# Copying the attention accumulators to two spare PSUM banks before the softmax is normalized

## The chip, the cores and the metric

The kernel runs on all 8 cores of one Trainium2 chip. Each core works on 2 of 16 sequences by itself; no data passes between cores. The time is device microseconds of the slowest core, from one launch. The profile is that of one execution, read on the slowest core (core 0). The engines are called PE (TensorE, matmuls), PEld (its weight loads), ACT (ScalarE), DVE (VectorE), POOL (GpSimd) and SP (SyncE).

## The reference

Two pre-norm layers, each an attention block and a feed-forward block with a residual. The change touches only the attention of the second layer, an ordinary softmax attention with 16 heads of 64 on 2,048 tokens:

```python
def _L1_attn_ref(x, wq, bq, wk, bk, wv, bv, wo, bo):
    q = jnp.einsum('bsd,hde->bhse', x, wq) + bq
    k = jnp.einsum('bsd,hde->bhse', x, wk) + bk
    v = jnp.einsum('bsd,hde->bhse', x, wv) + bv
    scores = jax.nn.softmax(jnp.einsum('bhse,bhte->bhst', q, k) * scale, axis=-1)
    att = jnp.einsum('bhst,bhte->bhse', scores, v)
    ...
    return att @ wo.T + bo

x = x + _L0_attn_ref(_layernorm(x), ...)
x = x + _L0_ffn_ref(_layernorm(x), ...)
x = x + _L1_attn_ref(_layernorm(x), ...)
x = x + _L1_ffn_ref(_layernorm(x), ...)
```

## The kernel before

For each sequence the residual stream R stays in SBUF, and four stages follow each other: `emit_l0_attn`, `emit_l0_ffn`, `emit_l1_attn`, `emit_l1_ffn`. There is no scheduler. Every instruction is recorded in program order (`Rec.op`, with the tiles that it reads and writes), each engine executes its own instructions in that order, and a semaphore wait is put in wherever an instruction reads or overwrites what another one wrote or still reads. For PSUM such dependencies go by whole banks of 2 KiB (`SB.k`), of which there are 8.

In `emit_l1_attn` keys and values of all heads are computed first. Then the queries are taken in 4 blocks of 512 (loop `iq`, `NIQ` = 512), and in each block the 16 heads in 8 pairs (loop `p`). One pair goes like this:

- Query projection (line 562): 8 matmuls into bank 0, and DVE adds the bias and writes `qsb` (line 567).
- The loop over 16 tiles of keys (`j`): for both heads (`hh`) the scores of a tile (line 552, banks 0 to 3), the exponential on ACT (line 576) into `pt`, and the probability-value matmul (line 586) into `PO[hh]`, bank 4 or 5. The value tiles have a column of ones behind each head's 64 columns, so that `PO[hh]` has 65 rows: 64 of the unnormalized result, and row 64 the sum Z of the exponentials.
- The tail, for each head in turn: ACT copies row 64 to `zrow` in bf16 (line 594); a matmul with a column of ones spreads it over 64 partitions in `PAux`, bank 6 (line 596); DVE takes its reciprocal into `zbb` (line 601) and multiplies `PO[hh]` with it into `att` (line 603).

After 8 pairs the block's output projection follows (lines 612 and 617, into `POut`, banks 6 and 7), and DVE adds it to R (line 622).

Three tiles lie over others to save room: `zbb` over `qsb`, `zrow` over `_pC`, which holds the probabilities of head 1, and `PAux` over the first output bank:

```python
_pA, _pB, _pC = ctx.sb(NIQ, BF16), ctx.sb(NIQ, BF16), ctx.sb(NIQ, BF16)
ptb = [[_pA, _pB], [_pC, _pC]]
zbb = ctx.A.at(qsb.off, NIQ, BF16)
zrow = ctx.A.at(_pC.off, NIQ, BF16)
PO = [ctx.pbank(4), ctx.pbank(5)]
PAux = ctx.pbank(6)
POut = [ctx.pbank(6), ctx.pbank(7)]
```

So the copy of a Z row waits for head 1's last probability-value matmul, the second broadcast waits until the first reciprocal has read `PAux`, and the next pair's `qsb` waits for both multiplies.

Of the kernel before, what the change touches and what calls it, by code (L numbers as in the profile page):

```python
# [328 lines left out]
class Ctx:  # L329
    def __init__(self, nc, rec, es, sbuf_bytes=212824):  # L330
# [3 lines left out]
        self.A = Arena(nc, es, "AR", sbuf_bytes, "sbuf")  # L334
        self.P = Arena(nc, es, "PS", 16 * 1024, "psum")
        self._uid = 0
# [113 lines left out]
def emit_l1_attn(ctx, R, w, T=2048, D=1024, H=16, DH=64):  # L450
    r = ctx.rec
# [9 lines left out]
    for i_ in range(nt):  # L461
        r.op("gpsimd", lambda g, i_=i_: g.memset(
            vtm[:, i_ * 1040: (i_ + 1) * 1040].rearrange("p (h x) -> p h x", x=65)[:, :, 64:65], 1.0),
            writes=[vtm.k(i_ * 1040, (i_ + 1) * 1040)])
# [19 lines left out]
    for h in range(H):  # L484
# [3 lines left out]
             writes=[wv_sb.K])  # L488
# [8 lines left out]
    for p in range(npair):  # L497
        for icol in range(T // 512):
            pp = pk[icol % 2]
            for c in range(nd):  # L500
# [3 lines left out]
                    start=(c == 0), stop=(c == nd - 1)),  # L504
                    reads=[warn[p].K, ufm.K], writes=[pp.K])
# [3 lines left out]
                reads=[pp.K, bk_cols.k(p, p + 1)], writes=[kfm[p].k(icol * 512, (icol + 1) * 512)])  # L509
    for i in range(nt):  # L510
        for half in range(2):
# [3 lines left out]
                start=True, stop=False),  # L515
                reads=[ctx.ones_row.K, bv_row.K], writes=[pp.K])
            for c in range(nd):
# [3 lines left out]
                    start=False, stop=(c == nd - 1)),  # L521
                    reads=[ufm.K, wv_sb.K], writes=[pp.K])
# [4 lines left out]
                reads=[pp.K], writes=[vtm.k(i * 1040 + half * 520, i * 1040 + half * 520 + 520)])  # L527
# [9 lines left out]
    NIQ = 512  # L537
# [3 lines left out]
    att = ctx.sb(npair * NIQ, BF16)  # L541
    zbb = ctx.A.at(qsb.off, NIQ, BF16)
    zrow = ctx.A.at(_pC.off, NIQ, BF16)
    PS = [[ctx.pbank(0), ctx.pbank(1)], [ctx.pbank(2), ctx.pbank(3)]]
    PO = [ctx.pbank(4), ctx.pbank(5)]
    PQ = [ctx.pbank(0), ctx.pbank(1)]
    PAux = ctx.pbank(6)
    POut = [ctx.pbank(6), ctx.pbank(7)]

    def st_mm(p, hh, j):  # L550
        ps = PS[hh][j % 2]
        r.op("tensor", lambda t, p=p, hh=hh, j=j, ps=ps: t.matmul(  # L552
            ps[:, 0:NIQ], kfm[p][hh * 64:(hh + 1) * 64, j * 128:(j + 1) * 128],
            qsb[hh * 64:(hh + 1) * 64, 0:NIQ],
            start=True, stop=True, tile_position=(hh * 64, 0)),
            reads=[kfm[p].K, qsb.K], writes=[ps.K])

    for iq in range(T // NIQ):
        for p in range(npair):
            pq = PQ[0]  # L560
            for c in range(nd):
                r.op("tensor", lambda t, p=p, c=c, pq=pq, iq=iq: t.matmul(
                    pq[:, 0:NIQ], warn[p][:, c * 128:(c + 1) * 128],
                    ufm[:, c * T + iq * NIQ: c * T + iq * NIQ + NIQ],
                    start=(c == 0), stop=(c == nd - 1)),
                    reads=[warn[p].K, ufm.K], writes=[pq.K])
            r.op("vector", lambda v, p=p, pq=pq: v.tensor_scalar(  # L567
                qsb[:, 0:NIQ], pq[:, 0:NIQ], bq_cols[:, p:p + 1], None, ALU.add),
                reads=[pq.K, bq_cols.k(p, p + 1)], writes=[qsb.K])
            st_mm(p, 0, 0)  # L570
            st_mm(p, 1, 0)
            for j in range(nt):
                for hh in range(2):
                    ps = PS[hh][j % 2]
                    pt = ptb[hh][j % 2]
                    r.op("scalar", lambda s, ps=ps, pt=pt: s.activation(  # L576
                        pt[:, 0:NIQ], ps[:, 0:NIQ], AF.Exp, bias=0.0, scale=0.125),
                        reads=[ps.K], writes=[pt.K])
                if j + 1 < nt:
                    st_mm(p, 0, j + 1)  # L580
                    st_mm(p, 1, j + 1)
                for hh in range(2):
                    h = 2 * p + hh
                    po = PO[hh]
                    pt = ptb[hh][j % 2]
                    r.op("tensor", lambda t, h=h, j=j, po=po, pt=pt: t.matmul(  # L586
                        po[0:65, 0:NIQ], vtm[:, j * 1040 + h * 65: j * 1040 + (h + 1) * 65],
                        pt[:, 0:NIQ], start=(j == 0), stop=(j == nt - 1)),
                        reads=[vtm.K, pt.K], writes=[po.K])
            for hh in range(2):  # L590
                po = PO[hh]
                def _zrow(s, po=po):
                    with ctx.nc.allow_low_precision(reason="Z row staged bf16"):
                        return s.copy(zrow[0:1, 0:NIQ], po[64:65, 0:NIQ])
                r.op("scalar", _zrow, reads=[po.K], writes=[zrow.K])
                r.op("tensor", lambda t: t.matmul(PAux[0:64, 0:NIQ], ctx.ones_row[0:1, 0:64],  # L596
                                                  zrow[0:1, 0:NIQ], start=True, stop=True),
                     reads=[ctx.ones_row.K, zrow.K], writes=[PAux.K])
                def _recip(v):
                    with ctx.nc.allow_low_precision(reason="1/Z stored bf16"):  # L600
                        return v.reciprocal(zbb[0:64, 0:NIQ], PAux[0:64, 0:NIQ])  # L601
                r.op("vector", _recip, reads=[PAux.K], writes=[zbb.K])
                r.op("vector", lambda v, p=p, hh=hh, po=po: v.tensor_tensor(
                    att[hh * 64:(hh + 1) * 64, p * NIQ:(p + 1) * NIQ], po[0:64, 0:NIQ],
                    zbb[0:64, 0:NIQ], ALU.mult),
                    reads=[po.K, zbb.K],
                    writes=[att.k(p * NIQ, (p + 1) * NIQ)])
        for tt in range(NIQ // 128):
            i = iq * (NIQ // 128) + tt
            for dh in range(2):  # L610
                PP = POut[dh]
                r.op("tensor", lambda t, dh=dh, PP=PP: t.matmul(
                    PP[:, 0:512], ctx.ones_row[0:1, 0:128], bo_row[0:1, dh * 512:(dh + 1) * 512],
                    start=True, stop=False),
                    reads=[ctx.ones_row.K, bo_row.K], writes=[PP.K])
                for p in range(npair):
                    r.op("tensor", lambda t, tt=tt, dh=dh, p=p, PP=PP: t.matmul(
                        PP[:, 0:512], att[:, p * NIQ + tt * 128: p * NIQ + (tt + 1) * 128],
                        woT[:, p * 1024 + dh * 512: p * 1024 + dh * 512 + 512],
                        start=False, stop=(p == npair - 1)),  # L620
                        reads=[att.K, woT.K], writes=[PP.K])
                r.op("vector", lambda v, i=i, dh=dh, PP=PP: v.tensor_tensor(
                    R[:, i * 1024 + dh * 512: i * 1024 + dh * 512 + 512],
                    R[:, i * 1024 + dh * 512: i * 1024 + dh * 512 + 512], PP[:, 0:512], ALU.add),
                    reads=[PP.K, R.k(i * 1024 + dh * 512, i * 1024 + dh * 512 + 512)],
                    writes=[R.k(i * 1024 + dh * 512, i * 1024 + dh * 512 + 512)])
# [34 lines left out]
def emit_l0_ffn(ctx, R, w, T=2048, D=1024, H=8, DH=64, E=5):  # L661
# [141 lines left out]
    zts = ctx.sb(E * 128, BF16)  # L803
    PS = [[ctx.pbank(0), ctx.pbank(1)], [ctx.pbank(2), ctx.pbank(3)]]
    PO = [ctx.pbank(4), ctx.pbank(5)]
# [4 lines left out]
    def st_mm(p, hh, j):  # L810
        ps = PS[hh][j % 2]
        r.op("tensor", lambda t, p=p, hh=hh, j=j, ps=ps: t.matmul(  # L812
            ps[:, 0:NIQ], kfm[p][hh * 64:(hh + 1) * 64, j * 128:(j + 1) * 128],
            qsb[hh * 64:(hh + 1) * 64, 0:NIQ],
            start=True, stop=True, tile_position=(hh * 64, 0)),
            reads=[kfm[p].K, qsb.K], writes=[ps.K])

    for iq in range(T // NIQ):
        for p in range(npair):
# [10 lines left out]
            for j in range(nt):  # L830
                for hh in range(2):
                    ps = PS[hh][j % 2]
                    pt = ptb[hh][j % 2]
# [758 lines left out]
```

How the kernel before makes its waits and increments, by code:

```python
            def body(engobj):  # L235
                for o in streams[e]:
                    for (kind, eng2), v in o.waits:
                        engobj.wait_ge(dsem[eng2] if kind == "D" else esem[eng2], v)
                    if o.fn is None:
                        continue
                    inst = o.fn(engobj)
                    if o.dma:
                        inst.then_inc(dsem[e], 16)
                    elif o.marked:
                        inst.then_inc(esem[e], 1)
```

## Time and profile before

| what | value |
|---|---|
| two timed runs | 11,506.18 and 11,665.35 us, median 11,585.77 |
| profiled execution, its own time | 11,344.99 us |
| its span on the slowest core | 11,343.5 us (cores 11,328.2 to 11,343.5) |
| mean granted TensorE clock | 0.749 on core 0, 0.748 to 0.750 on the others |
| second layer's attention behind its keys and values | two stretches, from 2,860 to 3,970 and from 8,560 to 9,645 us |

The profiled execution is faster than the two timed runs by 1.4% and 2.8%. Durations of single instructions come from it. A view of the timeline gives, for each instruction or merged run of like ones, its start, its length, its engine and line, what it writes and reads, and in brackets the idle time of its engine just before it with what ended that. A group by line gives the count, the busy time, the mean duration in ns, and the idle time ahead of these instructions.

### The profile page before, as it was taken

How to read it: one execution, taken by the hardware profiler on the slowest of the kernel's cores; microseconds unless marked ns; L12 is line 12 of the kernel's file. 1: busy time of each engine (PE TensorE's matmuls, PEld its weight loads, DVE VectorE, ACT ScalarE, POOL GpSimd, SP SyncE). 2: the span in 40 equal slices, each digit the busy share in tenths (PEclk: the TensorE clock that was granted, in tenths of full speed). 3: DMA queues.
4: the chain of work that ended last, by engine and by line, in shares of the span. 5: the costliest groups of instructions: out<-in, count | busy, mean ns of one | idle time of the engine just before them, and what ended most of it. 6: DMA issues, size and time to landing. Idle time of an engine off the chain costs nothing.

```text
span 11343.5 us, 100640 instructions; the slowest of 8 cores (11328.2 to 11343.5 us)
## 1 busy us (share of the span) xinstructions
PE 6743.8 (59%) x28142; PEld 2629.4 (23%) x28548; DVE 3972.9 (35%) x10242; ACT 3012.1 (27%) x6372; POOL 254.3 (2%) x410
## 2 busy tenths in 40 slices
PE   3344325544777748888833443255457777488888
PEld 1122112112222213333311221111122222133333
DVE  2443452233222233333424434522332222333334
ACT  1111123422555520111111111233225555201111
POOL 1000000001000000000000000000010000000000
PEclk7566557666888869999965665576668888699999
DMA  3000100003000011222220001000030000112121
GB/s 62 1 1 1 11 2 1 1 0 23 8 1 1 1 18 28 38 31 36 45 61 1 1 1 12 2 1 1 0 23 8 1 1 1 17 29 38 30 38 45
DMA packets 228448, 174.16 MB, mean 15 GB/s; under 512 B 137158, under 2 KB 188360, under 8 KB 227916
## 3 DMA queue, kind: packets, MB, share of 16 engines
q0 software_dynamic: 218688, 134.11, 9.0%
q1 hardware_dynamic: 9228, 33.58, 0.9%
q8 instruction: 257, 4.21, 0.1%
q14 instruction: 275, 2.25, 0.1%
HBM read 284.99 MB, written 16.78 MB: 27 GB/s over the span
## 4 chain that ended last, share of the span: by engine, by line
PE 46%; DVE 25%; ACT 12%; issue 12%; DMA 4%; DVEq 1%; SPq 0%; ACTq 0%; another core or an unknown queue 0%; POOL 0%; POOLq 0%
PE PS L1089 8%; PE PS L1102 5%; PE PS L586 5%; ACT AR L576 5%; DVE AR L601 4%; DVE AR L878 3%; DVE AR L1109 3%; PE PS L1462 2%; PE PS L1020 2%; PE PS L844 2%; PE PS L1041 2%; PE PS L1026 2%; DMA AR<-w2t 2%; PE PS L417 2%; PE PS L893 1%
## 5 line engine op out<-in xcount | busy, mean ns | idle before, releaser
L576 ACT ACTIVATE AR<-PS 128x512 bf16<-128x512 f32 x2048 | 1119.3, 595 | 1165.4 <-PE PS L552 1000.5
L1109 DVE SCALAR_TENSOR_TENSOR AR<-PS,AR 128x512 f32<-128x512 f32 x1024 | 767.9, 751 | 1399.1 <-PE PS L1102 1341.8
L1089 PE MATMUL PS<-AR 128*128 128x512 bf16 x4014 | 937.5, 389 | 198.4 <-DMA AR<-w2t 193.3
L1102 PE MATMUL PS<-AR 128*128 128x512 bf16 x4014 | 980.0, 378 | 87.9 <-ACT AR L1094 25.2
L586 PE MATMUL PS<-AR 128*65 128x512 bf16 x2048 | 845.1, 428 | 201.7 <-ACT AR L576 191.0
L601 DVE RECIPROCAL AR<-PS 64x512 bf16<-64x512 f32 x128 | 428.8, 3350 | 1462.6 <-PE PS L596 1462.6
L417 PE MATMUL PS<-AR 128*128 128x128 bf16 x1024 | 209.7, 267 | 1059.8 <-DVE AR L412 925.8
L1094 ACT ACTIVATE AR<-PS 128x512 bf16<-128x512 f32 x512 | 305.7, 597 | 1864.6 <-PE PS L1089 1864.6
L1089 PEld LDWEIGHTS PS<-AR 128*128 128x128 bf16 x4096 | 403.7, 99 | 715.0 <-issue 251.4
L834 ACT ACTIVATE AR<-PS 128x512 bf16<-128x512 f32 x1024 | 524.0, 596 | 48.4 <-PE PS L812 47.5
L1102 PEld LDWEIGHTS PS<-AR 128*128 128x128 bf16 x4096 | 345.0, 96 | 703.2 <-issue 434.4
L552 PE MATMUL PS<-AR 64*128 64x512 bf16 x2048 | 432.5, 429 | 111.9 <-DVE AR L567 111.9
L844 PE MATMUL PS<-AR 128*65 128x512 bf16 x1024 | 403.3, 418 | 29.4 <-ACT AR L834 18.9
L586 PEld LDWEIGHTS PS<-AR 128*65 128x65 bf16 x2048 | 228.0, 111 | 763.7 <-issue 763.7
L884 PE MATMUL PS<-AR 128*64 128x128 bf16 x160 | 45.4, 284 | 570.8 <-DVE AR L881 510.0
L417 PEld LDWEIGHTS PS<-AR 128*128 128x128 bf16 x1024 | 97.2, 104 | 1189.2 <-issue 1169.6
L878 DVE SCALAR_TENSOR_TENSOR AR<-AR 128x64 f32<-128x64 bf16 x1120 | 318.2, 284 | 121.1 <-DVE AR L878 5.5
L1350 PE MATMUL PS<-AR 128*128 128x128 bf16 x256 | 47.5, 288 | 500.7 <-DVE AR L1345 500.7
L858 DVE RECIPROCAL AR<-PS 128x1 f32<-128x1 bf16 x256 | 43.0, 168 | 861.3 <-PE PS L855 861.3
L1020 PE MATMUL PS<-AR 128*128 128x512 bf16 x1000 | 251.8, 393 | 125.1 <-DMA AR<-sfc3t 123.2
L1339 ACT ACTIVATE AR<-AR 128x1 f32<-128x1 f32 x128 | 25.9, 203 | 978.2 <-DVE AR L1337 978.2
L1462 PE MATMUL PS<-AR 128*128 128x256 bf16 x2048 | 265.6, 295 | 30.0 <-DMA AR<-L_attn_Wo 19.3
(229 smaller groups left out, 8223.4 us busy)
## 6 DMA issues: line engine op xcount, KB each, us to landing
AR<-w1t POOLq DMA_DIRECT2D x32, 1024.0 KB, 9.1
AR<-w2t POOLq DMA_DIRECT2D x32, 1024.0 KB, 9.0
AR<-x SPq DMA_DIRECT2D x32, 512.0 KB
y<-AR SPq DMA_DIRECT2D x32, 512.0 KB
AR<-sfc1t POOLq DMA_DIRECT2D x8, 1024.0 KB, 10.2
AR<-sfc2t POOLq DMA_DIRECT2D x8, 1024.0 KB, 15.5
AR<-sfc3t POOLq DMA_DIRECT2D x8, 1024.0 KB, 12.3
AR<-L_attn_Wq POOLq DMA_DIRECT2D x16, 256.0 KB, 13.7
```

Of the source, the lines that this page charges most:

```text
L417: r.op("tensor", lambda t, c=c, p_=p_, utt=utt: t.transpose(p_[:, 0:128], utt[:, c * 128:(c + 1) * 128], ctx.ident[:, 0:128]), reads=[utt. ...
L576: r.op("scalar", lambda s, ps=ps, pt=pt: s.activation(pt[:, 0:NIQ], ps[:, 0:NIQ], AF.Exp, bias=0.0, scale=0.125), reads=[ps.K], writes=[pt.K])
L586: r.op("tensor", lambda t, h=h, j=j, po=po, pt=pt: t.matmul(po[0:65, 0:NIQ], vtm[:, j * 1040 + h * 65: j * 1040 + (h + 1) * 65], pt[:, 0:N ...
L601: return v.reciprocal(zbb[0:64, 0:NIQ], PAux[0:64, 0:NIQ])
L834: r.op("scalar", lambda s, ps=ps, pt=pt: s.activation(pt[:, 0:NIQ], ps[:, 0:NIQ], AF.Exp, bias=0.0, scale=0.125), reads=[ps.K], writes=[pt.K])
L844: r.op("tensor", lambda t, h=h, j=j, po=po, pt=pt: t.matmul(po[0:65, 0:NIQ], vtm[:, j * 520 + h * 65: j * 520 + (h + 1) * 65], pt[:, 0:NIQ ...
L878: r.op("vector", lambda v, zsl=zsl, msl=msl, asl=asl: v.scalar_tensor_tensor(zsl, asl, msl, zsl, ALU.mult, ALU.add), reads=[attm.K, maskd. ...
L1020: r.op("tensor", lambda t, sl=sl, tb=tb, sc=sc, c=c: t.matmul(PG1[:, 0:512], sfc1T[:, c * SLAB + sc * 128: c * SLAB + (sc + 1) * 128], ufm ...
L1089: r.op("tensor", lambda t, e=e, tb=tb, hc=hc, c=c, PHx=PHx, w1T=w1T: t.matmul(PHx[:, 0:512], w1T[:, c * 512 + hc * 128: c * 512 + (hc + 1) ...
L1102: r.op("tensor", lambda t, tt=tt, dh=dh, hc=hc, PMx=PMx, hw=hw, w2T=w2T: t.matmul(PMx[:, 0:512], hw[:, hc * 512 + tt * 128: hc * 512 + tt ...
L1109: r.op("vector", lambda v, i=i, e=e, dh=dh, PMx=PMx: v.scalar_tensor_tensor(moeacc[:, i * D + dh * 512: i * D + dh * 512 + 512], PMx[:, 0: ...
L1462: r.op("tensor", lambda t, oc=oc, c=c, pp=pp, wsb=wsb, gi=gi: t.matmul(pp[:, 0:GT], wsb[:, c * 1024 + oc * 128: c * 1024 + (oc + 1) * 128] ...
```

## The change

Two PSUM banks, 6 and 7, get the name `POev`; outside the tail they hold the output projection as before. In the tail of a pair each head now begins with a DVE copy of `PO[hh]` (65 rows of 512 fp32) to `POev[hh]`. The Z row and the final multiply read that copy. The broadcast of the Z row is written over rows 0 to 63 of `PO[hh]`, in place of `PAux`, and the reciprocal reads it there. The arithmetic stays the same.

```diff
+    POev = [ctx.pbank(6), ctx.pbank(7)]
...
             for hh in range(2):
                 po = PO[hh]
-                def _zrow(s, po=po):
+                poev = POev[hh]
+                r.op("vector", lambda v, po=po, poev=poev: v.tensor_copy(
+                    poev[0:65, 0:NIQ], po[0:65, 0:NIQ]),
+                    reads=[po.K], writes=[poev.K])
+                def _zrow(s, poev=poev):
                     with ctx.nc.allow_low_precision(reason="Z row staged bf16"):
-                        return s.copy(zrow[0:1, 0:NIQ], po[64:65, 0:NIQ])
-                r.op("scalar", _zrow, reads=[po.K], writes=[zrow.K])
-                r.op("tensor", lambda t: t.matmul(PAux[0:64, 0:NIQ], ctx.ones_row[0:1, 0:64],
-                                                  zrow[0:1, 0:NIQ], start=True, stop=True),
-                     reads=[ctx.ones_row.K, zrow.K], writes=[PAux.K])
-                def _recip(v):
+                        return s.copy(zrow[0:1, 0:NIQ], poev[64:65, 0:NIQ])
+                r.op("scalar", _zrow, reads=[poev.K], writes=[zrow.K])
+                r.op("tensor", lambda t, po=po: t.matmul(
+                    po[0:64, 0:NIQ], ctx.ones_row[0:1, 0:64], zrow[0:1, 0:NIQ],
+                    start=True, stop=True),
+                    reads=[ctx.ones_row.K, zrow.K], writes=[po.K])
+                def _recip(v, po=po):
                     with ctx.nc.allow_low_precision(reason="1/Z stored bf16"):
-                        return v.reciprocal(zbb[0:64, 0:NIQ], PAux[0:64, 0:NIQ])
-                r.op("vector", _recip, reads=[PAux.K], writes=[zbb.K])
-                r.op("vector", lambda v, p=p, hh=hh, po=po: v.tensor_tensor(
-                    att[hh * 64:(hh + 1) * 64, p * NIQ:(p + 1) * NIQ], po[0:64, 0:NIQ],
+                        return v.reciprocal(zbb[0:64, 0:NIQ], po[0:64, 0:NIQ])
+                r.op("vector", _recip, reads=[po.K], writes=[zbb.K])
+                r.op("vector", lambda v, p=p, hh=hh, poev=poev: v.tensor_tensor(
+                    att[hh * 64:(hh + 1) * 64, p * NIQ:(p + 1) * NIQ], poev[0:64, 0:NIQ],
                     zbb[0:64, 0:NIQ], ALU.mult),
-                    reads=[po.K, zbb.K],
+                    reads=[poev.K, zbb.K],
                     writes=[att.k(p * NIQ, (p + 1) * NIQ)])
```

How the instructions stand. AR is the SBUF arena that holds all tiles, PS the PSUM arena; in brackets is the engine whose semaphore an instruction waits for. First DVE, before, from the first query copy of a block to the first reciprocal of the second pair:

```order
L567 TENSOR_SCALAR AR<-PS,AR 128x512 [waits Stensor]
L601 RECIPROCAL AR<-PS 64x512 [waits Svector,Stensor]
L603 TENSOR_TENSOR AR<-PS,AR 64x512 [waits Svector]
L601 RECIPROCAL AR<-PS 64x512 [waits Svector,Stensor]
L603 TENSOR_TENSOR AR<-PS,AR 64x512 [waits Svector]
L567 TENSOR_SCALAR AR<-PS,AR 128x512 [waits Svector,Stensor]
L601 RECIPROCAL AR<-PS 64x512 [waits Svector,Stensor]
```

The same place on DVE now (line 568 is the query copy, 594 the new copy, 607 the reciprocal, 609 the multiply):

```order
L568 TENSOR_SCALAR AR<-PS,AR 128x512 [waits Stensor]
L594 COPY PS<-PS 65x512 [waits Stensor]
L607 RECIPROCAL AR<-PS 64x512 [waits Stensor]
L609 TENSOR_TENSOR AR<-PS,AR 64x512 [waits Svector]
L594 COPY PS<-PS 65x512
L607 RECIPROCAL AR<-PS 64x512 [waits Svector,Stensor]
L609 TENSOR_TENSOR AR<-PS,AR 64x512 [waits Svector]
L568 TENSOR_SCALAR AR<-PS,AR 128x512 [waits Svector,Stensor]
```

A copy stands ahead of each reciprocal; the second one stands behind the first head's multiply and waits for nothing itself.

PE, before, at the end of a pair's loop over key tiles and at the start of the next pair (line 596 is the broadcast of the Z row, 562 the next pair's query projection):

```order
L552 MATMUL PS<-AR 128x512 x2
L586 MATMUL PS<-AR 65x512 [waits Sscalar] x4
L596 MATMUL PS<-AR 64x512 [waits Sscalar]
L596 MATMUL PS<-AR 64x512 [waits Svector,Sscalar]
L562 MATMUL PS<-AR 128x512 [waits Dgpsimd]
L562 MATMUL PS<-AR 128x512 x7
L552 MATMUL PS<-AR 128x512 [waits Svector]
```

The same place on PE now (601 is the broadcast):

```order
L553 MATMUL PS<-AR 128x512 x2
L587 MATMUL PS<-AR 65x512 [waits Sscalar] x4
L601 MATMUL PS<-AR 64x512 [waits Svector,Sscalar] x2
L563 MATMUL PS<-AR 128x512 [waits Dgpsimd]
L563 MATMUL PS<-AR 128x512 x7
L553 MATMUL PS<-AR 128x512 [waits Svector]
```

The order on PE is the same. Both broadcasts now wait for DVE (for the copy out of the bank that they overwrite) and for ACT (the Z row), where before only the second one waited for DVE (for the first reciprocal). On ACT the copies of the two Z rows also stand where they stood, and now wait for DVE's copies as well.

## Rows read from the trace of the kernel before

**Rows 1.** The page's head, and busy time, share and instructions of each engine.

```profile
span 11343.5 us, 100640 instructions; the slowest of 8 cores (11328.2 to 11343.5 us)
PE 6743.8 (59%) x28142; PEld 2629.4 (23%) x28548; DVE 3972.9 (35%) x10242; ACT 3012.1 (27%) x6372; POOL 254.3 (2%) x410
```

**Rows 2.** Windows of the attention stage: busy PE, PEld, DVE, ACT, POOL; clock, DMA, GB/s.

```profile
2860.00:3970.00 1110.00, 781.09 (x2628) 228.71 (x2664) 305.18 (x194) 598.78 (x1092) 1.75 (x2) 0.82 0.01 2
8560.00:9645.00 1085.00, 762.87 (x2548) 222.53 (x2581) 300.39 (x194) 580.85 (x1061) 0.87 (x1) 0.81 0.00 1
```

**Rows 3.** Groups by line, tail of a pair: busy us, mean ns, idle before, releaser.

```profile
L601 DVE RECIPROCAL AR<-PS 64x512 bf16<-64x512 f32 x128 | 428.8, 3350 | 1462.6 <-PE PS L596 1462.6
L594 ACT CAST AR<-PS 1x512 bf16<-1x512 f32 x128 | 73.9, 577 | 80.7 <-PE PS L596 41.2 <-PE PS L586 39.5
L596 PE MATMUL PS<-AR 1*64 1x512 bf16 x128 | 64.5, 504 | 290.3 <-DVE AR L601 237.9 <-ACT AR L594 52.4
```

**Rows 4.** Timeline of one pair's tail, all engines.

```profile
3225.06 0.86 PE L586 MATMUL PS<-AR 128*65 128x512 bf16 x2 [0.18 <-ACT AR L576]
...
3226.28 0.38 PE L586 MATMUL PS<-AR 128*65 128x512 bf16 x1 [0.35 <-ACT AR L576]
3226.74 0.58 ACT L594 CAST AR<-PS 1x512 bf16<-1x512 f32 x1 [0.61 <-PE PS L586]
...
3227.47 0.37 PE L596 MATMUL PS<-AR 1*64 1x512 bf16 x1 [0.81 <-ACT AR L594]
3227.93 0.58 ACT L594 CAST AR<-PS 1x512 bf16<-1x512 f32 x1 [0.61 <-PE PS L596]
3227.94 3.35 DVE L601 RECIPROCAL AR<-PS 64x512 bf16<-64x512 f32 x1 [22.59 <-PE PS L596]
3231.40 0.68 DVE L603 TENSOR_TENSOR AR<-PS,AR 64x512 bf16<-64x512 f32 x1
...
3231.55 0.60 PE L596 MATMUL PS<-AR 1*64 1x512 bf16 x1 [3.71 <-DVE AR L601]
...
3232.26 3.35 DVE L601 RECIPROCAL AR<-PS 64x512 bf16<-64x512 f32 x1 [0.18 <-PE PS L596]
3232.48 3.19 PE L562 MATMUL PS<-AR 128*128 128x512 bf16 x7 [0.33 <-issue]
...
3235.71 0.69 DVE L603 TENSOR_TENSOR AR<-PS,AR 64x512 bf16<-64x512 f32 x1
3236.57 0.75 DVE L567 TENSOR_SCALAR AR<-PS,AR 128x512 bf16<-128x512 f32 x1 [0.18 <-DVE AR L603]
```

**Rows 5.** Timeline of the layernorm stage: an ACT instruction that waits for DVE.

```profile
2704.25 0.21 DVE L404 TENSOR_SCALAR AR<-AR 128x1 f32<-128x1 f32 x1
2704.55 0.29 ACT L407 ACTIVATE AR<-AR 128x1 f32<-128x1 f32 x1 [1.28 <-DVE AR L404]
```

**Rows 6.** Groups by line: DVE instructions of 512 columns, the nearest copy and the fastest.

```profile
L1049 DVE COPY AR<-PS 128x512 f32<-128x512 f32 x64 | 44.3, 692 | 20.5 <-PE PS L1041 20.5
L774 DVE TENSOR_TENSOR AR<-AR 128x512 bf16<-128x512 bf16 x128 | 55.5, 433 | 14.7 <-DVE AR L771 1.8
```

**Rows 7.** Timeline of PE in one loop over key tiles: early and later score matmuls.

```profile
3207.74 0.61 PE L552 MATMUL PS<-AR 64*128 64x512 bf16 x2
...
3209.27 0.61 PE L552 MATMUL PS<-AR 64*128 64x512 bf16 x2
...
3211.73 0.39 PE L552 MATMUL PS<-AR 64*128 64x512 bf16 x2
...
3212.95 0.39 PE L552 MATMUL PS<-AR 64*128 64x512 bf16 x2
```

**Rows 8.** Timeline of DVE: first reciprocals, of a block's first pair and of its last.

```profile
3163.78 3.35 DVE L601 RECIPROCAL AR<-PS 64x512 bf16<-64x512 f32 x1 [21.73 <-PE PS L596]
...
3942.53 3.35 DVE L601 RECIPROCAL AR<-PS 64x512 bf16<-64x512 f32 x1 [23.13 <-PE PS L596]
```

## The prediction

> **What bounds the kernel now.** I read the page's head first: the span is 11343.5 us and no engine is busy for more than 59% of it, so a share of busy time decides nothing [rows 1]. The change sits in the second layer's attention, so I took the windows of that stage next: two stretches of about 1,110 and 1,085 us, one per sequence, with TensorE (PE) busy 70%, ScalarE (ACT) 54%, VectorE (DVE) 28% and a mean granted clock of 0.82 and 0.81 [rows 2]. Here too no engine is full: a chain of waits that passes from engine to engine sets the time. Then the groups by line: the reciprocal of line 601 runs 128 times (two heads, 8 pairs, 4 blocks of queries, 2 sequences), so there are 64 pair tails in the program [rows 3].
>
> The timeline of one tail shows the chain [rows 4]. The last probability-value matmul of head 1 starts at 3226.28 and lasts 0.38. ACT copies the Z row of head 0 at 3226.74, PE broadcasts it at 3227.47, and DVE's reciprocal runs from 3227.94. ACT has copied the second Z row already at 3227.93, but the second broadcast starts only at 3231.55, 3.71 us idle, "<-DVE AR L601": it must overwrite PAux, which the first reciprocal is reading. Yet this wait costs next to nothing. DVE has the multiply of head 0 to do (3231.40, 0.68), the broadcast runs beside it, and the second reciprocal starts at 3232.26 after only 0.18 idle. From the first reciprocal to the second is 4.32 us, and 4.31 more to the query copy of line 567, which opens the next pair; the next projection (line 562) runs in that shadow and is over at 3235.67, 0.90 before the copy. So in the tail DVE is the bound: 2 x (3.35 + 0.68) plus gaps. The reader should see that PE's long wait lies beside full DVE work; the only thing on the path is the 0.18.
>
> **The change, part by part.** Per pair it adds two DVE copies (65x512, fp32, PSUM to PSUM). The Z row and the multiply now read the copy, and the broadcast and reciprocal use the old PO bank. The second broadcast no longer waits for the first reciprocal through PAux. But the order on DVE is copy, reciprocal, multiply, copy, reciprocal, multiply: the second copy stands behind the first multiply, and the second Z row, the second broadcast and the next pair's projection stand behind that copy. A wait on DVE is thus traded for a longer one.
>
> The copy's duration. Before shows no copy into PSUM. The nearest row is a copy of 512 fp32 columns from PSUM to SBUF, 692 ns; that is my value, since the multiply on 64 partitions (0.68) takes hardly less than that copy on 128. From below 0.43 us, the fastest 512-column DVE row here; from above 1.38, twice the nearest row, as if read and write shared one port [rows 6].
>
> First copy. Head 0's last matmul ends about 3225.92 (the merged pair of 3225.06 + 0.86), while DVE is idle. The copy runs about 3226.02 to 3226.71, beside head 1's last matmul, which ends 3226.66. The Z row waited for that matmul before, since its buffer lies over head 1's probabilities; now it waits for the copy, with 0.09 from a DVE end to an ACT start (2704.46 to 2704.55 [rows 5]): 3226.80 in place of 3226.74. Cost 0.06 us; what hides the rest is that last matmul and the exponential ahead of it. With a copy of 1.38 the cover is gone and it costs 0.75; with 0.43 it costs 0.
>
> Second half, counted from the first reciprocal's start [rows 4, 5]: its end and a gap, 3.46; multiply 0.68, to 4.14; gap to the copy 0.05 (between 0 and the 0.18 of a DVE row that waits; the copy waits for nothing by the order); copy 0.69, to 4.88; to ACT 0.09; Z row 0.58, to 5.55; to PE 0.15 (3227.32 to 3227.47); from the second broadcast's start to the second reciprocal 0.71 (3231.55 to 3232.26). Sum 6.41 against 4.32: 2.09 more. The remainder is as before: reciprocal, multiply and query copy 4.31. The projection, queued on PE behind the broadcast, keeps its distance to it, so it still ends 0.90 early and stays hidden. The next pair's matmuls into PO wait for reciprocals that end long before. In the last pair of a block the output projection takes the query copy's place and waits for the same multiply. The two output banks are now shared with the copies, but DVE finishes the additions out of them before it reaches the next copy, in its own order.
>
> Per pair 0.06 + 2.09 = 2.15 us; times 64 = 138 us. Against the profiled execution of 11,344.99 us (span 11,343.5 and about 1.5 around it) that is 11,483 us, +1.2%. The two timed runs stand 1.4% and 2.8% above that execution (11,506 and 11,665, median 11,586); the added time is the same in either, so on the scale of the median 11,724 us.
>
> Bounds: with the short copy 2.15 - 0.06 - 0.26 = 1.83 per pair, 117 us; with the long one 2.15 + 0.69 + 0.69 = 3.53, 226 us.
>
> One more term has its own bounds, PE's clock. Every second broadcast takes about 0.60 us where the first takes 0.37 [rows 4]: after the 3.71 us of idle PE is at its lower level (1.2 of 2.4 GHz), and it stays there through the projection and the first three or so key tiles, whose steps are 1.53 us apart (3207.74 to 3209.27) against 1.22 later (3211.73 to 3212.95) [rows 7]. How many tiles are slow differs from pair to pair: DVE's idle before the first reciprocal, which spans that loop, is 21.73 in a block's first pair and up to 23.13 [rows 8], on average (1462.6 - 64 x 0.18) / 64 = 22.67 [rows 3]. In the changed kernel PE's gap grows to about 5.8 us, but the clock is down at its end already now, and from the second broadcast on the activity is the same. I take no change, with plus or minus 0.4 us per pair, 26 us in all, for tails that fall otherwise.
>
> **The rivals.**
> A. The clock returns later. If the longer gap left PE at the lower level for the whole loop, about 13 more of 16 tiles would take 0.31 us more each: 4.0 us per pair, 258 us, in all 396, +3.5%: 11,741, on the median's scale 11,982. It passes 2% (227 us) from (227 - 138) / 64 = 1.4 us per pair, 4 to 5 more slow tiles. For it: the clock does react to this gap. Against it: the loop comes back within a few tiles after every tail, and that part is untouched. The Trainium skill, "TensorE: Matmul & The Clock Gate", section "HAM oscillation — how this bites in real kernels", holds that an idle gap beyond a certain length throttles PE, so that each burst begins slow; the slow second broadcast agrees, and by that rule a longer gap could hurt, but the price has been paid already.
> B. The copy into PSUM costs twice the nearest row: 226 us, +2.0%: 11,571, or 11,812. For it: no row shows such a write. Against it: apart from the reciprocal, the DVE rows of 512 fp32 columns seen here (copy, multiply, query copy) lie within 0.68 and 0.75 us [rows 4, 6].
> C. The second copy gets ahead of the first reciprocal, the way the buffers would allow. Then Z row and broadcast of head 1 lie in the reciprocal's shadow, the 0.18 nearly goes, the projection starts 3.6 us earlier, and the loop starts warm as in a block's first pair: 22.67 - 21.73 = 0.94, together 1.0 us per pair, 64 us less, 11,281, or 11,522. Against it stands the order on DVE. The Trainium skill, "PSUM — Partial Sum Buffer", section "Engine vs sequencer instructions", says that VectorE's queue is strictly first in, first out; by that rule this case can't happen; no row here shows it by itself.
> D. The change doesn't reach the end: something I don't see hides the second copy's path, and the time moves by under 0.3 us per pair, 20 us: about 11,350, or 11,591. Against it: the query copy follows the second multiply by 0.18, so a late reciprocal moves everything behind it.
>
> **How the numbers follow.** Forecast 0.74, A 0.08, B 0.08, C 0.04, D 0.06. The forecast's own range is 138 with bounds 117 to 226 for the copy and 26 either way for the clock, on a base that itself lies between 11,345 and 11,665. So the range is 11,440 to 11,880: below, 11,345 plus 95; above, 11,665 plus 215. It holds the forecast, B and D, parts of C and the lower half of A. A measurement of this kernel tells about 2% from no change. Forecast, C and D lie within; B lies on the edge, half and half; A is slower. Slower by over 2%: A 0.08, half of B 0.04 and 0.03 for a sum mis-sized upward, 0.15; faster by over 2%: 0.02; within: 0.83.
>
> **What would show it.** Right: 128 copies near 0.69 us; from first to second reciprocal about 6.4 us; the second reciprocal idle some 2.3 us, released by the broadcast; the second broadcast released by ACT's Z row, after some 5.8 us idle; DVE's first idle stretch ended by the copy, and the time from query copy to first reciprocal unchanged within 0.4. Wrong: copies above 1 us (B), more than five slow tiles per loop (A), a copy between the first Z row and the first reciprocal (C), or a spacing near 4.3 (D).

## The result, and the profile after

The changed kernel took 11,592 us (median of 27 runs, 11,454 to 11,838), the kernel before 11,538 us in 26 runs beside it (11,337 to 11,812). The ratio is 1.0112, with a 95% interval of 1.0073 to 1.015: slower by about 1.1%, where 138 us or 1.2% were forecast. In many runs the cores of one die (0 to 3 or 4 to 7), or of both, were granted a lower clock and took up to 4% longer, whatever the kernel; so the two medians, over all runs, lie only 54 us apart, the ratio goes by the faster runs alone, and the experiments are compared by the slowest core of those dies whose four cores all ran at the kernel's full mean clock. By that measure before takes 11,341 us (23 dies, 11,321 to 11,353) and after 11,458 us (25 dies, 11,444 to 11,473), 117 us more. In the sitting of the first experiments alone it is 11,337 us (5 dies) and 11,466 us (3 dies), 129 us more.

The rows of after are from core 0 of a run of the changed kernel (span 11431.1 us, mean granted clock 0.748). First its groups by line in the tail: busy us, mean ns, idle before, releaser. They answer to [rows 3].

```profile
L607 DVE RECIPROCAL AR<-PS 64x512 bf16<-64x512 f32 x128 | 428.8, 3350 | 184.3 <-PE PS L601 184.3
L594 DVE COPY PS<-PS 65x512 f32<-65x512 f32 x128 | 88.1, 688 | 1322.0 <-PE PS L587 1322.0
L599 ACT CAST AR<-PS 1x512 bf16<-1x512 f32 x128 | 74.0, 578 | 398.0 <-DVE PS L594 398.0
L601 PE MATMUL PS<-AR 1*64 1x512 bf16 x128 | 66.9, 523 | 419.4 <-ACT AR L599 419.4
```

The copies are there, 128 of them, 688 ns each. The long idle of DVE now lies ahead of them, and the releasers have changed hands all along the chain: the Z row on ACT waits for DVE's copy (398 us, where it was 81 for PE), the broadcast on PE for ACT (419 us, where 238 of 290 were for DVE's reciprocal).

The timeline of one tail answers to [rows 4]:

```profile
3244.50 0.86 PE L587 MATMUL PS<-AR 128*65 128x512 bf16 x2 [0.18 <-ACT AR L577]
...
3245.47 0.69 DVE L594 COPY PS<-PS 65x512 f32<-65x512 f32 x1 [21.09 <-PE PS L587]
...
3245.71 0.38 PE L587 MATMUL PS<-AR 128*65 128x512 bf16 x1 [0.35 <-ACT AR L577]
3246.25 0.58 ACT L599 CAST AR<-PS 1x512 bf16<-1x512 f32 x1 [0.68 <-DVE PS L594]
...
3246.97 0.37 PE L601 MATMUL PS<-AR 1*64 1x512 bf16 x1 [0.89 <-ACT AR L599]
3247.45 3.35 DVE L607 RECIPROCAL AR<-PS 64x512 bf16<-64x512 f32 x1 [1.29 <-PE PS L601]
3250.91 0.68 DVE L609 TENSOR_TENSOR AR<-PS,AR 64x512 bf16<-64x512 f32 x1
3251.51 0.68 DVE L594 COPY PS<-PS 65x512 f32<-65x512 f32 x1
3252.28 0.58 ACT L599 CAST AR<-PS 1x512 bf16<-1x512 f32 x1 [5.45 <-DVE PS L594]
3253.01 0.60 PE L601 MATMUL PS<-AR 1*64 1x512 bf16 x1 [5.66 <-ACT AR L599]
3253.54 3.59 PE L563 MATMUL PS<-AR 128*128 128x512 bf16 x8
3253.71 3.35 DVE L607 RECIPROCAL AR<-PS 64x512 bf16<-64x512 f32 x1 [1.52 <-PE PS L601]
3257.17 0.69 DVE L609 TENSOR_TENSOR AR<-PS,AR 64x512 bf16<-64x512 f32 x1
3258.03 0.75 DVE L568 TENSOR_SCALAR AR<-PS,AR 128x512 bf16<-128x512 f32 x1 [0.18 <-DVE AR L609]
```

From the first reciprocal to the second it is 6.26 us now (3247.45 to 3253.71), where it was 4.32. Between them DVE itself stands idle for 1.52 us, where it was 0.18: the engine that bounds the tail waits for two others, and these wait for a copy that stood behind its multiply. From there to the query copy nothing changed, 4.32 against 4.31.

The whole stage can be measured by two rows, its first query copy and its last addition to R. The first sequence of before, DVE:

```profile
2863.93 0.75 DVE L567 TENSOR_SCALAR AR<-PS,AR 128x512 bf16<-128x512 f32 x1 [1.04 <-PE PS L562]
...
3969.72 0.69 DVE L622 TENSOR_TENSOR AR<-AR,PS 128x512 f32<-128x512 f32 x1 [1.46 <-PE PS L617]
```

And of after:

```profile
2863.26 0.75 DVE L568 TENSOR_SCALAR AR<-PS,AR 128x512 bf16<-128x512 f32 x1 [1.04 <-PE PS L563]
...
4034.58 0.69 DVE L628 TENSOR_TENSOR AR<-AR,PS 128x512 f32<-128x512 f32 x1 [1.47 <-PE PS L623]
```

The stage went from 1,106.5 to 1,172.0 us; the same two rows in the second sequence give 1,109.9 and 1,171.6. Together that is 127 us, or 1.99 per pair. Cores 1 to 3 give 126 to 128 us. The span of core 0 grew by only 88 us, since the last feed-forward stage behind it was 33 us shorter (1,668 against 1,701); on cores 1, 2 and 3 that stage was 27, 3 and 1 us shorter, and their spans grew by 108 to 134 us. The change doesn't touch that stage, and its length differs as much between the cores of one run: 1,666 to 1,701 us with the copies on ScalarE, an experiment below. So the time came in where it was forecast, and the span of one core is too coarse a measure for it.

### The profile page after: what moved, and what is told of

Same layout as the page of the kernel before. It is cut to its first block, busy times and chain, and to the rows that moved or that the text cites. A ratio compares the mean times of both kernels' runs of the same rounds, so it can differ in the third digit from the quotient of the medians.

```text
span 11780.7 us, 100958 instructions; the slowest of 8 cores (11597.6 to 11780.7 us)
## 1 busy us (share of the span) xinstructions
PE 7171.5 (61%) x28142; PEld 2720.7 (23%) x28548; DVE 4056.6 (34%) x10370; ACT 3011.2 (26%) x6372; POOL 255.1 (2%) x410
## 4 chain that ended last, share of the span: by engine, by line
PE 52%; DVE 23%; issue 10%; ACT 10%; DMA 3%; DVEq 1%; SPq 0%; ACTq 0%; another core or an unknown queue 0%; POOL 0%; POOLq 0%
PE PS L1095 9%; PE PS L1108 9%; PE PS L587 5%; DVE AR L607 4%; ACT AR L577 3%; DVE AR L884 3%; PE PS L1026 2%; PE PS L1032 2%; PE PS L1468 2%; PE PS L1047 2%; PE PS L850 2%; PE PS L553 2%; PE PS L417 1%; DMA AR<-w2t 1%; PE PS L899 1%
## 5 line engine op out<-in xcount | busy, mean ns | idle before, releaser
L1095 PE MATMUL PS<-AR 128*128 128x512 bf16 x4014 | 1093.0, 437 | 188.2 <-DMA AR<-w2t 180.8
L1108 PE MATMUL PS<-AR 128*128 128x512 bf16 x4014 | 1133.0, 427 | 23.3 <-ACT AR L1100 3.7
L1095 PEld LDWEIGHTS PS<-AR 128*128 128x128 bf16 x4096 | 445.1, 109 | 817.7 <-issue 760.4
L594 DVE COPY PS<-PS 65x512 f32<-65x512 f32 x128 | 88.1, 688 | 1340.3 <-PE PS L587 1340.3
L1108 PEld LDWEIGHTS PS<-AR 128*128 128x128 bf16 x4096 | 371.2, 103 | 764.2 <-issue 717.2
L417 PEld LDWEIGHTS PS<-AR 128*128 128x128 bf16 x1024 | 97.4, 104 | 1188.2 <-issue 1168.3
L1026 PE MATMUL PS<-AR 128*128 128x512 bf16 x1000 | 274.8, 421 | 112.5 <-DMA AR<-sfc3t 110.4
L601 PE MATMUL PS<-AR 1*64 1x512 bf16 x128 | 63.9, 499 | 419.2 <-ACT AR L599 419.2
```

Source lines behind the costliest of these rows:

```text
L417: r.op("tensor", lambda t, c=c, p_=p_, utt=utt: t.transpose(p_[:, 0:128], utt[:, c * 128:(c + 1) * 128], ctx.ident[:, 0:128]), reads=[utt. ...
L1026: r.op("tensor", lambda t, sl=sl, tb=tb, sc=sc, c=c: t.matmul(PG1[:, 0:512], sfc1T[:, c * SLAB + sc * 128: c * SLAB + (sc + 1) * 128], ufm ...
L1095: r.op("tensor", lambda t, e=e, tb=tb, hc=hc, c=c, PHx=PHx, w1T=w1T: t.matmul(PHx[:, 0:512], w1T[:, c * 512 + hc * 128: c * 512 + (hc + 1) ...
L1108: r.op("tensor", lambda t, tt=tt, dh=dh, hc=hc, PMx=PMx, hw=hw, w2T=w2T: t.matmul(PMx[:, 0:512], hw[:, hc * 512 + tt * 128: hc * 512 + tt ...
```

## The experiments

The table has what all of them are judged by. The first three columns of numbers are means over the tails of one profile, worked out from the timeline: first to second reciprocal; end of the last probability-value matmul to the next query copy; query copy to the next first reciprocal, which spans the loop over key tiles. Cores of one profile differ by up to 0.1 us, and by 0.4 in the second column of the row with four projections (core 7 stands there). The last is the median of the full-clock dies, with their number. For copies on ScalarE and for two banks there are also ratios of whole runs against before, 0.989 (0.973 to 1.006) and 0.985 (0.981 to 0.990); die by die these kernels are 6 and 3 us longer than before, and the argument goes by the dies. The second and the third column share the piece from the last matmul to the first reciprocal.

| kernel | reciprocal to reciprocal | last matmul to query copy | query copy to reciprocal | full-clock dies, us |
|---|---|---|---|---|
| before | 4.32 | 9.97 | 23.42 | 11,341 (23) |
| changed | 6.26 | 11.98 | 23.50 | 11,458 (25) |
| second copy, unread | 4.67 | 10.31 | 23.40 | 11,372 (2) |
| second copy twice | 7.06 | 12.80 | 23.55 | 11,519 (4) |
| both copies first | 4.24 | 9.98 | 23.65 | 11,347 (7) |
| copies on ScalarE | 4.32 | 9.99 | 23.58 | 11,347 (6) |
| two banks, no copies | 4.32 | 9.98 | 23.57 | 11,344 (5) |
| two banks, projection four times | 4.32 | 11.85 | 22.76 | 11,461 (6) |
| one reciprocal for both heads | none | 6.45 | 23.53 | 11,121 (11) |

**The changed kernel again**, unaltered.

> The changed kernel unaltered, on the same chip as the three runs beside it. Theory (the second copy, Z row and broadcast stand in a row on the path): ratio 1.011 to 1.012 as timed already; from the first reciprocal's start to the second's 6.26 us in every pair (4.32 before), the last probability-value matmul to the query copy 2.0 us later than before, and the query copy to the next first reciprocal 23.5 us (23.42 before). Rival clock theory (the longer gap of TensorE leaves it slow for longer): that last stretch 0.5 us or more above 23.42.

Its spacing is 6.26 in every tail, and the loop 23.46 to 23.54 on cores 0 to 3. The clock theory wanted 23.9 and falls. The count of slow tiles says the same: of the steps from one tile's scores to the next, 2.7 to 3.1 per loop are over 1.4 us on these cores, 3.0 to 3.1 before.

**A second copy that nobody reads**, put into the kernel before.

```diff
-                r.op("scalar", _zrow, reads=[po.K], writes=[zrow.K])
+                zop = r.op("scalar", _zrow, reads=[po.K], writes=[zrow.K])
+                if hh == 1:
+                    r.op("vector", lambda v, po=po: v.tensor_copy(
+                        POut[1][0:65, 0:NIQ], po[0:65, 0:NIQ]),
+                        reads=[po.K], writes=[POut[1].K], deps=[zop])
```

> Before, with a copy of head 1's PO into bank 7 placed on DVE between the first multiply and the second reciprocal, which nobody reads; Z row and broadcast as before. Theory: only the copy's own time is on the path, 0.61 us behind the multiply and less the 0.18 us idle that it fills: first to second reciprocal 4.32 + 0.45 to 0.6 = 4.77 to 4.93, 29 to 39 us in all, ratio 1.003. Rival (the copies' own DVE time carries the cost, and who reads them does not matter): first to second reciprocal about 6.26, ratio 1.011.

The timeline of one tail, core 6 (line 605 is the reciprocal, 597 the copy):

```profile
3249.21 3.35 DVE L605 RECIPROCAL AR<-PS 64x512 bf16<-64x512 f32 x1 [22.84 <-PE PS L600]
3252.66 0.68 DVE L607 TENSOR_TENSOR AR<-PS,AR 64x512 bf16<-64x512 f32 x1
3252.81 0.60 PE L600 MATMUL PS<-AR 1*64 1x512 bf16 x1 [3.71 <-DVE AR L605]
3253.27 0.68 DVE L597 COPY PS<-PS 65x512 f32<-65x512 f32 x1
...
3253.89 3.35 DVE L605 RECIPROCAL AR<-PS 64x512 bf16<-64x512 f32 x1
```

The copy lies between multiply and reciprocal without any idle, and costs 0.35 us, less than the 0.45 to 0.6 expected: it starts 0.07 before the multiply's end, takes the old gap's place, and the reciprocal follows it as closely. So of the 1.94 us that the change adds between the reciprocals only 0.35 is the copy's own time on DVE. The other 1.59 comes from what was put behind it, Z row and broadcast. The rival that DVE's own work is the cost falls.

**The second copy twice**, in the changed kernel.

```diff
                     reads=[po.K], writes=[poev.K])
+                if hh == 1:
+                    r.op("vector", lambda v, po=po, poev=poev: v.tensor_copy(
+                        poev[0:65, 0:NIQ], po[0:65, 0:NIQ]),
+                        reads=[po.K], writes=[poev.K])
```

> The changed kernel with head 1's copy done twice. Theory: the extra copy lies on the path at its full pace, 0.61 to 0.69 us: first to second reciprocal 6.87 to 6.95, TensorE's gap 6.3 us, ratio 1.0145 to 1.016 against before. Rival clock theory: besides that the stretch from query copy to first reciprocal grows again, by 0.2 us or more above that of the changed kernel, ratio 1.017 or more.

Timeline of a tail, core 0 (line 598 is the extra copy, 603 the Z row, 605 the broadcast):

```profile
3247.91 0.68 DVE L594 COPY PS<-PS 65x512 f32<-65x512 f32 x1
3248.70 0.69 DVE L598 COPY PS<-PS 65x512 f32<-65x512 f32 x1
3249.48 0.58 ACT L603 CAST AR<-PS 1x512 bf16<-1x512 f32 x1 [6.25 <-DVE PS L598]
3250.20 0.60 PE L605 MATMUL PS<-AR 1*64 1x512 bf16 x1 [6.46 <-ACT AR L603]
```

With readers behind it, one more copy costs 0.80 us, its 0.69 and 0.11 of waiting for the first one, whose bank it overwrites (a gap that I had left out), so that there are 7.06 us between the reciprocals; my 6.87 to 6.95 was too short by that. On the dies it is 61 us more than the changed kernel, or 53 against its three dies in the same sitting, where 0.80 x 64 is 51. The longer gap of TensorE (6.46) again leaves the loop where it was. The unread copy and this one are a pair: the same instruction costs 0.35 when nobody waits for its result and 0.80 when somebody does.

**Both copies first**, the same instructions in another order; run twice.

```diff
             for hh in range(2):
+                r.op("vector", lambda v, po=PO[hh], poev=POev[hh]: v.tensor_copy(
+                    poev[0:65, 0:NIQ], po[0:65, 0:NIQ]),
+                    reads=[PO[hh].K], writes=[POev[hh].K])
+            for hh in range(2):
                 po = PO[hh]
                 poev = POev[hh]
-                r.op("vector", lambda v, po=po, poev=poev: v.tensor_copy(
-                    poev[0:65, 0:NIQ], po[0:65, 0:NIQ]),
-                    reads=[po.K], writes=[poev.K])
...
+            for hh in range(2):
+                po = PO[hh]
+                poev = POev[hh]
                 def _recip(v, po=po):
```

> The changed kernel with both copies, then both Z rows and broadcasts, then both reciprocals and multiplies; the same instructions and bytes, other order. Theory (place in DVE's order decides): second copy, Z row and broadcast lie beside the first reciprocal, first to second reciprocal 4.25 to 4.32, the projection starts 3.6 us earlier but ends long before the query copy; time of before within 0.3%, ratio 0.998 to 1.002. Rival C of the prediction (loop starts warm as in a block's first pair): another 0.94 us less per pair, ratio 0.994. Rival clock theory: TensorE now waits some 6 us between projection and scores, so that the loop starts colder: query copy to first reciprocal 23.9 or more, ratio 1.002 to 1.006. Rival that copies or banks themselves cost: ratio 1.005 or more with 4.9 or more between the reciprocals.

> The changed kernel with both copies ahead once more, since its first profile lay on cores at a lower clock throughout. Theory: first to second reciprocal 4.24, query copy to first reciprocal 23.5 to 23.6 as with two banks, time of before, ratio 0.998 to 1.002. Rival (the early projection costs clock): query copy to first reciprocal stays at 23.9 on cores at 0.748 too, ratio 1.003.

Timeline of a tail in the second run, core 0 (592 copy, 600 Z row, 602 broadcast, 611 reciprocal):

```profile
3224.86 1.42 DVE L592 COPY PS<-PS 65x512 f32<-65x512 f32 x2 [21.09 <-PE PS L587]
...
3226.84 3.35 DVE L611 RECIPROCAL AR<-PS 64x512 bf16<-64x512 f32 x1 [0.56 <-PE PS L602]
3227.55 0.60 PE L602 MATMUL PS<-AR 1*64 1x512 bf16 x1 [0.81 <-ACT AR L600]
...
3230.30 0.68 DVE L613 TENSOR_TENSOR AR<-PS,AR 64x512 bf16<-64x512 f32 x1
3231.08 3.35 DVE L611 RECIPROCAL AR<-PS 64x512 bf16<-64x512 f32 x1
```

All of the loss is gone: 4.24 between the reciprocals, and the dies at 11,347, 6 us above before. Both copies lie in the time in which DVE would have waited for the first Z row and broadcast. This is the run that shows the cause: the same copies, banks and readers, and only the place in DVE's order is another. The rival that the loop would then start warm (0.994) falls too: it is 23.65, not 22.5. In the first run the stretch was 23.94 to 24.12, on cores with a mean granted clock of 0.70 to 0.71; in the second it is 23.65 at 0.748. That is 0.23 us more than before, of which 0.08 is the later first reciprocal, and not the 0.5 that I had feared of an early projection.

**The copies on ScalarE**, at the same place in the program.

```diff
-                r.op("vector", lambda v, po=po, poev=poev: v.tensor_copy(
+                r.op("scalar", lambda s, po=po, poev=poev: s.copy(
```

> The changed kernel with both copies done by ScalarE instead of VectorE, at the same place of the program. Theory (it is the place behind the first multiply in DVE's order that costs): the second copy and Z row run on ScalarE beside the first reciprocal; first to second reciprocal 4.24 to 4.32, no second wait of about 2 us; the early projection leaves the loop colder as with both copies first (query copy to first reciprocal 23.9); ratio 1.000 to 1.003. Rival (the copies out of PO, or the broadcast into PO, cost by themselves): 4.9 or more between the reciprocals, ratio 1.005 or more.

Timeline of a tail, core 0:

```profile
3228.39 0.58 ACT L594 COPY PS<-PS 65x512 f32<-65x512 f32 x1
3229.11 0.58 ACT L599 CAST AR<-PS 1x512 bf16<-1x512 f32 x1
3229.71 0.56 ACT L594 COPY PS<-PS 65x512 f32<-65x512 f32 x1
...
3230.51 0.58 ACT L599 CAST AR<-PS 1x512 bf16<-1x512 f32 x1 [0.24 <-PE PS L601]
3230.52 3.35 DVE L607 RECIPROCAL AR<-PS 64x512 bf16<-64x512 f32 x1 [22.74 <-PE PS L601]
```

Four instructions in a row on ACT, the last beside the first reciprocal; 4.32 us between the reciprocals, and 11,347 on the dies. On an engine that stands idle in the tail the evacuation is free to within these 6 us, which answers the second part of the rival: broadcasting into PO costs nothing either. The loop is 23.58 us; my 23.9 was too much.

**Two banks for the broadcast and no copies**, the wait of [rows 4] removed by itself.

```diff
-    PAux = ctx.pbank(6)
+    PAuxs = [ctx.pbank(6), ctx.pbank(7)]
...
+                PAux = PAuxs[hh]
```

> Before, with a PAux bank of its own for each head (6 and 7) and no copies: the second broadcast no longer waits for the first reciprocal. Theory: the removed wait was covered by DVE, first to second reciprocal 4.24 (0.08 less); since the projection now runs right behind the broadcasts, TensorE waits long before the scores and the loop is 23.9, 0.5 us longer: ratio 1.000 to 1.003. Rival C of the prediction (loop warm, 22.5): ratio 0.994. If the wait through PAux had mattered: 0.98 to 0.99.

Timeline of a tail, core 0 (597 broadcast, 562 projection, 602 reciprocal, 604 multiply):

```profile
3230.57 3.35 DVE L602 RECIPROCAL AR<-PS 64x512 bf16<-64x512 f32 x1 [23.38 <-PE PS L597]
3231.28 0.56 PE L597 MATMUL PS<-AR 1*64 1x512 bf16 x1 [0.81 <-ACT AR L594]
3231.77 3.36 PE L562 MATMUL PS<-AR 128*128 128x512 bf16 x8
...
3234.88 3.35 DVE L602 RECIPROCAL AR<-PS 64x512 bf16<-64x512 f32 x1 [0.17 <-DVE AR L604]
...
3240.09 1.04 PE L552 MATMUL PS<-AR 64*128 64x512 bf16 x4 [4.96 <-DVE AR L567]
```

PE's 3.71 us of idle is gone, the second broadcast comes 2.9 us earlier, and the second reciprocal starts exactly as late as before. Even the 0.17 stays, now "<-DVE": it had been DVE's wait for its own multiply (4.32, where I had expected 4.24). The wait through PAux was worth nothing at all: the dies differ by 3 us. PE's idle has only moved, to the place ahead of the scores (4.96), and the loop is 0.15 longer. My 23.9 was too much.

These rows also show what the prediction had not seen. No wait of PE between the loop and the projection is longer than 0.81 us here, and yet the second broadcast takes 0.56 and the projection 3.36, where that of a block's first pair takes 1.89. The second broadcast is over 0.45 us in 34 to 38 of 64 tails on each core (in all 64 before and after the change), and the projection behind a tail runs at the upper level throughout in only 2 to 4 of 56. So the clock falls around a tail without the wait of 3.71 us too; with that wait it has fallen by the second broadcast every time.

**The same with every projection done four times** (the last one counts).

```diff
-            for c in range(nd):
+            for c in [c_ for _ in range(4) for c_ in range(nd)]:
```

> The same with every query projection done four times over (the last one counts), so that TensorE is busy nearly up to the scores. Clock theory (a long wait ahead of the loop makes its first tiles slow): the loop starts at the upper level, query copy to first reciprocal about 22.5 in all pairs, 0 to 1 slow tile; ratio 0.992 to 0.996, in spite of 1,536 more matmuls. Rival (the loop's length has nothing to do with what TensorE did before): 23.4 to 23.9, ratio 1.000 to 1.003.

Timeline, core 7 (the first row is the projection of a block's first pair):

```profile
2860.28 7.08 PE L562 MATMUL PS<-AR 128*128 128x512 bf16 x32
...
3245.70 9.54 PE L562 MATMUL PS<-AR 128*128 128x512 bf16 x32
...
3255.35 0.75 DVE L567 TENSOR_SCALAR AR<-PS,AR 128x512 bf16<-128x512 f32 x1 [2.44 <-PE PS L562]
3256.25 0.61 PE L552 MATMUL PS<-AR 64*128 64x512 bf16 x4 [1.01 <-DVE AR L567]
```

Half a hit. The loop does get shorter, 22.76 with 1.7 slow steps (over 1.4 us) in place of 3.0, so its length does depend on what PE did before. But the time is 120 us longer than before, not 0.4 to 0.8% shorter: the first 12 or so of the 32 matmuls stand 0.43 us apart and the others 0.22, so that they take 9.54 us where a block's first pair takes 7.08, and DVE waits 2.44 for them. Two or three projections might win something; that was not tried.

**One reciprocal for both heads.** The broadcasts go through two half rows of ones into rows 0 to 63 and 64 to 127 of one bank, and DVE inverts all 128 rows at once. Z row 0 lies over `_pA`, so that it need not wait for head 1's last matmul.

```diff
+        self.half_rows = [self.sb(128, BF16), self.sb(128, BF16)]
...
+                r.op("tensor", lambda t, hh=hh, hr=hr, zr=zr: t.matmul(
+                    PAux[0:128, 0:NIQ], hr[0:1, 0:128], zr[0:1, 0:NIQ],
+                    start=(hh == 0), stop=(hh == 1)),
...
+                    return v.reciprocal(zbb[:, 0:NIQ], PAux[:, 0:NIQ])
```

> Before, with both Z rows spread into one bank of 128 partitions (two accumulating matmuls with half rows of ones) and one reciprocal of 128x512 for both heads. Theory (DVE's chain is the bound of the tail): the reciprocal takes 3.35 us whatever the partitions, so that one of two goes, 3.35 + 0.11 + 0.2 of gaps per pair, 3.6 to 3.7 us, 230 to 236 in all, less up to 32 for a colder loop: ratio 0.979 to 0.983. Rival (a reciprocal of 128 partitions takes twice as long): ratio 1.0.

> The kernel with one reciprocal for both heads once more, for a ratio with an interval. Theory: DVE's chain of the tail is 3.5 us shorter per pair (6.45 from the last probability-value matmul to the query copy, 9.97 before), 225 us in all: ratio 0.980, between 0.978 and 0.983. Rival (the lower clock of a busier chip eats the gain): 0.99 or more.

The tail in the second run, core 0 (604 broadcast, 610 reciprocal, 614 both multiplies, 572 query copy):

```profile
3224.13 0.37 PE L604 MATMUL PS<-AR 1*128 1x512 bf16 x1 [0.22 <-ACT AR L601]
3224.61 3.36 DVE L610 RECIPROCAL AR<-PS 128x512 bf16<-128x512 f32 x1 [23.04 <-PE PS L604]
...
3228.07 1.47 DVE L614 TENSOR_TENSOR AR<-PS,AR 64x512 bf16<-64x512 f32 x2
3229.72 0.75 DVE L572 TENSOR_SCALAR AR<-PS,AR 128x512 bf16<-128x512 f32 x1 [0.18 <-DVE AR L614]
```

The reciprocal of 128 partitions takes 3.36 us where that of 64 took 3.35. From the last matmul to the reciprocal it is 1.3 us in both kernels, so all of the gain lies behind the reciprocal's start. From the last matmul to the query copy it is 6.45 us instead of 9.97; times 64 that is 225 us, and the dies show 11,121, 220 us or 1.9% less than before, 337 less than the changed kernel. It beats both, by shortening what DVE has to do in the tail.

## Why the prediction was right

The bound. That DVE bounds the tail and PE's wait of 3.71 us lies beside full work was read from [rows 4]; two banks without copies shows it, as the wait went and the time stayed. One detail was off: I had the 0.18 between multiply and second reciprocal as the remnant of that wait, and it belongs to DVE itself.

The first copy. 0.06 us per pair was forecast, hidden beside the last matmul. The Z row starts 0.16 after that matmul's end (3246.09 to 3246.25), where it was 0.08, so the cost was 0.08 and the rest lay hidden: right.

The second half. 2.09 us more was forecast, 1.94 measured. The copy took 688 ns for 692. The term that was mis-sized is the gap in front of it: taken as 0.05 behind the multiply, it starts 0.08 ahead of the multiply's end. The reciprocal's idle was 1.52, not 2.3: I had added the copy to it, though DVE is busy during that; the prediction's own sum gives 1.53 (from 4.88 to 6.41).

The clock. Plus or minus 0.4 around nothing was set. The stretch from query copy to first reciprocal grew by 0.04 to 0.12, and 0.08 of that is the first Z row. The second broadcast takes 0.60 in every tail of both kernels, though the gap grew from 3.71 to 5.66, forecast at 5.8: the price had been paid before, and rival A falls. The prediction laid the low clock to the wait of 3.71 us; two banks shows that the clock falls around most tails without it.

The sum. 2.15 forecast, 1.99 measured by the stage, 127 us for 138; 117 on all the dies and 129 on those of one sitting. The forecast time of 11,724 us is 1.1% above the 11,592 measured: 48 us of that because its base was the median of two runs (26 give 11,538), and 84 us because the medians lie 54 us apart and not 138. The time alone decides little. The stated range is 440 us wide, and its ends, 95 and 215 above the base, are not the 91 and 252 that its terms add up to; by the median rival D's 11,591 fits better than the forecast. It is the spacing of 6.26 us between the reciprocals that bears the forecast out.

The rivals. B (a dear copy into PSUM) fell with 688 ns. C's condition was made true by putting both copies first, and its price was wrong: the step "the loop starts warm as in a block's first pair" failed. In a block's first pair the projection stands directly ahead of the scores; here an early projection leaves PE idle for 5 us ahead of them, and the loop is 23.6, not 22.5. D fell with the 6.26 us and the 1.52 us in which DVE waits.

## What to carry to other kernels

Before a wait is removed, look at what the engine that bounds the stretch does during it: a wait of 3.71 us beside full DVE work was worth nothing, and the copies that removed it cost 2 us. Where engines work in program order, an evacuation belongs ahead of the long instruction or on an engine that is idle, since its price is not its own 0.35 us but everything that waits behind it. Then shorten what the bounding engine does: here two reciprocals of 64 partitions became one of 128 at the same duration.

## What the runs showed that was not expected

The last feed-forward stage took 1,666 to 1,701 us on the eight cores of one run (copies on ScalarE), whose attention stages agreed within 3 us; why was not tried. A copy from PSUM to PSUM took 0.57 us on ScalarE (group mean 569 ns) and 0.69 on VectorE. With two banks PE fell to its lower level around most tails, though it had been idle for under 1 us at a time; thirty-two projection matmuls behind such a tail took 9.54 us in place of 7.08.
